# Fetching one row slot of seven tiles row by row from SyncE beside GpSimd's indirect gathers

## The chip, the cores and the metric

The kernel runs on one core of a Trainium2 chip. The metric is device time in microseconds (us) of one launch.

## The reference, cut to what matters

1,024 tokens (64 x 16) of 128 numbers pass through a masked projection, two delta-rule attention blocks with a feed-forward between them, and a product-key layer at the end. The change touches only this last layer:

```python
best_s, best_pos = jax.lax.top_k(all_scores, K)             # K = 8 for each of 8 heads: 64 slots a token
indices = jnp.take_along_axis(all_idx, best_pos, axis=-1)   # rows of a table of 16384
w_down = w_down_embed[indices]
w_up = w_up_embed[indices]
x = jnp.einsum('nd,nhkd->nhk', q_tok, w_down)
x = jax.nn.gelu(x)
vals = x * jax.nn.softmax(best_s, axis=-1)
out = jnp.einsum('nhk,nhkd->nd', vals, w_up)
```

So each token needs 64 rows of the two tables, at places that its own scores pick. The host lays the two tables side by side, so that one row of `table` is 256 floats (1 KB): the down half and the up half.

## The kernel before, in words

The first 130 us load the projection's weights (SyncE issues these loads, line 297), mask and multiply them, and bring the sum `h` back through DRAM as `h_tok`, with the token on the partition. From then on the work goes in 8 tiles (TILES) of 128 tokens. Every tile passes attention, feed-forward, attention, scores and top 8, and then the table layer with its 64 slots (SLOTS). A slot is one row for each of the 128 tokens.

The tiles overlap by a hand-written order, one list of calls for each engine: a prologue, and then `step(f, m, t, c, d)`, in which tile f is in its first attention, m in its second, t in the choice of rows, c in the table layer and d in its end. The order inside a step is fixed, so an engine that waits for one call holds up all calls behind it.

The names that the prediction uses:

- `idx_all` [128, 8, 64] holds the row numbers. VectorE (DVE) writes a tile's 64 at the end of `pair_numbers` (line 1002) and adds one to `idx_ready`. Tile 0 comes in two halves, so tile t is complete at `idx_ready` = t + 2.
- GpSimd (POOL), lines 318 to 333, issues one indirect gather for each slot, 512 in all. Each reads 128 row numbers and writes `rows_got[:, s, :]`, a view of `ring`. It signals `got[s // 8]`. Ahead of each quarter of a tile (16 slots, a chunk) it waits for `up_done`, since the slots are still read by the tile before: the last chunk waits until all 8 parts of that tile are used.
- `dot(t, m)` on VectorE (lines 1019 to 1029) waits for `got[m]` and multiplies the 8 slots of part m with the query. `cube`, ScalarE's `gelu`, and `gate` make the slot's weight `val`.
- `diagonals(t, m)` on ScalarE (line 467) spreads the weights of a part over 8 diagonal matrices. `up(t, m)` on TensorE (line 1665) multiplies them with the up halves and signals `up_done`.
- `finish(t)` (line 1096) adds the sum to `h_tok` and signals `out_ready`. SyncE (SP) then stores the tile (line 314). After line 310 this is all that SyncE does.

In `step`, VectorE's order is: `dot(c, 1)` to `dot(c, 4)`, `key_tops(t, ...)` with `finish(d)` among them, `dot(c, 5)`, `pair_numbers(t)` with t = c + 1, then `dot(c, 6)`, `dot(c, 7)`, `hand_over_query(t)` and `dot(t, 0)`. So the row numbers of tile c + 1 are written before `dot(c, 7)`, and the store of tile c comes in the middle of the next step.

Of the kernel before, what the change touches and what calls it, by code (L numbers as in the profile page):

```python
# [30 lines left out]
ALU = mybir.AluOpType  # L31
# [4 lines left out]
S, P = 16, 128  # L36
# [4 lines left out]
SLOTS = H * K  # L41
TILES = B * S // P
# [36 lines left out]
CHUNKS = 4  # L79
CS = SLOTS // CHUNKS  # L80
PARTS = 8
SP = SLOTS // PARTS
HALF_STEPS = 2 * (S // 4) + 12
GROUPS = ((0, 1), (1, 2), (2, 5), (5, TILES))
SEARCHED = (0, 2, 1, 3)
LAST = TILES - 1


def build(nc, weight, x_t, mask, packed, bias, rows, fconst, table, h_dram, out):
    with ExitStack() as ctx:  # L90
        def sb(name, shape, dt=F32):
            return ctx.enter_context(nc.sbuf_tensor(name, shape, dt))

        def sem(name):
            return ctx.enter_context(nc.semaphore(name))
# [14 lines left out]
        x_mem = sb("x_mem", [P, (GC + 1) * B])  # L110
        ring = sb("ring", [P, SLOTS * 2 * P])
        rows_got = ring[:, :].rearrange("p (s n) -> p s n", n=2 * P)
        w_rest = ring[:, RING * SLOT:RING * SLOT + S * P].rearrange("p (e q) -> p e q", e=S)

        def ring_slot(n):
# [75 lines left out]
        idx_all = sb("idx_all", [P, TILES, SLOTS], U32)  # L191
        q_now = sb("q_now", [P, P])
        prod = mask_mem[:, 0:SP * P].rearrange("p (s q) -> p s q", s=SP)
# [5 lines left out]
        diag = mask_mem[:, CS * P:2 * CS * P].rearrange("p (b s q) -> p b s q", b=2, s=SP)  # L199
# [5 lines left out]
        def bank(n, lo=0, hi=512):  # L205
            return ps[:, 512 * n + lo:512 * n + hi]
# [4 lines left out]
        def row_bank(k, lo, hi):  # L211
            return bank(SOLVE[0 if k < FIRST_ROWS else 1][0], lo, hi)

        UP = 7
# [30 lines left out]
                                     for name in (  # L245
# [18 lines left out]
        qh_ready, qh_moved, scores_ready = sem("qh_ready"), sem("qh_moved"), sem("scores_ready")  # L264
        top_shifted, top_exped, idx_ready = sem("top_shifted"), sem("top_exped"), sem("idx_ready")
        got = [sem(f"got{n}") for n in range(PARTS)]
        u_ready, th_ready, val_ready, diag_ready, up_done = (sem("u_ready"), sem("th_ready"), sem("val_ready"),
                                                             sem("diag_ready"), sem("up_done"))
        end_diag = sem("end_diag")
# [4 lines left out]
        def at(t, a_tile, n):  # L274

            return t * a_tile + n

        block = ctx.enter_context(nc.Block())


        @block.sync
        def _(sp):
            main = GC * P
            w_view = weight[:, 0:main, :].rearrange("(f j i) (p c) q -> f i p j (c q)", f=2, j=2, p=P)
            sp.dma_start(x_mem[:, 0:GC * B], x_t[0:main, :].rearrange("(p c) b -> p (c b)", p=P)).then_inc(x_landed, 16)
            sp.dma_start(x_mem[0:REST + 1, GC * B:(GC + 1) * B], x_t[main:G + 1, :]).then_inc(x_landed, 16)
            sp.dma_start(mask_mem[:, 0:main], mask[0:main, :].rearrange("(p c) q -> p (c q)", p=P)).then_inc(mask_landed, 16)
            sp.dma_start(mask_mem[0:REST, main:main + P], mask[main:G, :]).then_inc(mask_landed, 16)
            sp.dma_start(w_rest[0:REST, :, :], weight[:, main:G, :].rearrange("e p q -> p e q")).then_inc(rest_landed, 16)
            sp.dma_start(w_rest[REST:REST + 1, :, :], bias.unsqueeze(0)).then_inc(rest_landed, 16)  # L290
            for n in range(LOADS):
                f, i, grp = n // HALF_LOADS, n // WG % (S // 4), n % WG
                if n >= RING:
                    sp.wait_ge(w_used, n - RING + 1)
                slot, first = ring_slot(n).rearrange("p (j k) -> p j k", j=2), CG * P * grp
                if n < LOADS - 1:
                    sp.dma_start(slot, w_view[f, i, :, :, first:first + CG * P]).then_inc(w_landed[n % RING], 16)
                else:
                    middle = FIRST_CHUNKS * P
                    sp.dma_start(slot[:, :, 0:middle], w_view[f, i, :, :, first:first + middle]  # L300
                                 ).then_inc(w_landed[n % RING], 16)
                    sp.dma_start(slot[:, :, middle:CG * P], w_view[f, i, :, :, first + middle:first + CG * P]
                                 ).then_inc(end_landed, 16)

            h_view = h_dram.rearrange("b (f j i) q -> j b f (i q)", f=2, j=2)
            sp.wait_ge(h_copied, 2)
            for j in range(2):
                sp.dma_start(h_view[j], h_cols[B * j:B * (j + 1), :, :]).then_inc(h_stored, 16)
            sp.wait_ge(h_stored, 32)
            sp.dma_start(h_tok[:, :, :], h_dram.rearrange("(t a) e q -> (a e) t q", t=TILES)).then_inc(h_loaded, 16)  # L310
            out_view = out.rearrange("(t a) e q -> t (a e) q", t=TILES)
            for t in range(TILES):
                sp.wait_ge(out_ready, t + 1)
                sp.dma_start(out_view[t, :, :], h_tok[:, t, :]).then_inc(out_stored, 16)
            sp.wait_ge(out_stored, 16 * TILES)


        @block.gpsimd
        def _(pool):
            for t in range(TILES):  # L320
                for c in range(CHUNKS):
                    if c == 0:
                        pool.wait_ge(idx_ready, t + 2 if t > 0 else 1)
                    if t == 0 and c == CHUNKS // 2:
                        pool.wait_ge(idx_ready, 2)
                    if t > 0:
                        pool.wait_ge(up_done, at(t, PARTS, 2 * (c + 1) - PARTS))
                    for s in range(CS * c, CS * (c + 1)):
                        landed = got[0] if t == LAST and s >= SLOTS - SP // 2 else got[s // SP]
                        pool.indirect_dma_start(  # L330
                            out=rows_got[:, s, :], out_offset=None, in_=table,
                            in_offset=bass.IndirectOffsetOnAxis(ap=idx_all[:, t, s:s + 1], axis=0)
                        ).then_inc(landed, 16)
# [3 lines left out]
        def _(act):  # L337
# [132 lines left out]
            def last_gelu(n):  # L470
                first, end = PIECES[n]
                act.wait_ge(u_ready, at(LAST, CHUNKS, CHUNKS + n))
                nc.scalar.activation(th[:, first:end], g3[:, first:end], ACT.Tanh,
                                     scale=0.7978845608028654).then_inc(th_ready, 1)

            def last_diagonals(n):
                first, end = PIECES[n]
                act.wait_ge(val_ready, at(LAST, CHUNKS, CHUNKS + n))
                if n < 2:
# [211 lines left out]
        def _(dve):  # L691
            v = nc.vector
# [102 lines left out]
            for n in range(LOADS):  # L795
# [3 lines left out]
                for first, end in ((0, FIRST_CHUNKS), (FIRST_CHUNKS, CG)):  # L799
# [3 lines left out]
                    m = mask_mem[:, P * (CG * grp + first):P * (CG * grp + end)]  # L803
# [215 lines left out]
            def dot(t, m):  # L1019

                if m == 0:
                    dve.wait_ge(query_ready, t + 1)
                else:
                    dve.wait_ge(dotted, at(t, SLOTS, SP * m))
                dve.wait_ge(got[m], at(t, 16 * SP, 16 * SP))
                for k in range(SP):
                    s = SP * m + k
                    v.scalar_tensor_tensor(prod[:, k, :], rows_got[:, s, 0:P], 1.0, q_now[:, :], ALU.mult,  # L1028
                                           ALU.mult, accum_out=xd[:, s:s + 1]).then_inc(dotted, 1)

            def cube(t, c):
# [19 lines left out]
            def last_dots(n):  # L1051

                first, end = PIECES[n]
                dve.wait_ge(dotted, at(LAST, SLOTS, first))
                dve.wait_ge(got[(PARTS - 2, PARTS - 1, 0)[n]], (16 * SP * TILES, 16 * SP * LAST + 8 * SP, 16 * SP * TILES + 8 * SP)[n])
                for s in range(first, end):
                    v.scalar_tensor_tensor(prod[:, s % SP, :], rows_got[:, s, 0:P], 1.0, q_now[:, :], ALU.mult,
                                           ALU.mult, accum_out=xd[:, s:s + 1]).then_inc(dotted, 1)
# [384 lines left out]
        def _(pe):  # L1443
# [11 lines left out]
            mm = nc.tensor.matmul  # L1455
# [14 lines left out]
            for n in range(LOADS):  # L1470
                f, i, grp = n // HALF_LOADS, n // WG % (S // 4), n % WG
                w = ring_slot(n).rearrange("p (j c q) -> p j c q", j=2, c=CG)
                for k in range(CG):
# [4 lines left out]
                    c = CG * grp + k  # L1478
                    for j in range(2):
                        last = nc.tensor.matmul(bank(f)[B * j:B * (j + 1), P * i:P * (i + 1)], x_mem[:, B * c:B * (c + 1)],  # L1480
                                                w[:, j, k, :], start=False,
                                                stop=(i == S // 4 - 1 and c == GC - 1))
# [175 lines left out]
            def up(t, m):  # L1658

                pe.wait_ge(diag_ready, at(t, PARTS, m + 1))  # L1660
                if m == 0 and t > 0:
                    pe.wait_ge(out_ready, t)
                for k in range(SP):
                    s = SP * m + k
                    last = mm(bank(UP, 0, P), diag[:, m % 2, k, :], rows_got[:, s, P:2 * P],  # L1665
                              start=(s == 0), stop=(s == SLOTS - 1))
                last.then_inc(up_done, 1)

# [407 lines left out]
```

## Time and profile before

| | |
|---|---|
| time of 2 runs | 895.29 and 896.98 us, median 896.13 |
| profiled execution, its own time | 895.5 us |
| its span in the trace | 893.7 us |
| busy in the span | TensorE 654.7, VectorE 650.6, ScalarE 379.1, GpSimd 496.0 us |
| mean granted TensorE clock | 0.859 |

All durations in the text come from this one execution. Between its span and its own time lie 1.8 us. In the trace, SPq stands for DMA issues on SyncE's queue and POOL for GpSimd's gathers. A gather's busy time is shorter than the distance to the next one, since the sequencer needs some time ahead of each.

### The profile page before, as it was taken

How to read it: one execution, taken by the hardware profiler on the slowest of the kernel's cores; microseconds unless marked ns; L12 is line 12 of the kernel's file. 1: busy time of each engine (PE TensorE's matmuls, PEld its weight loads, DVE VectorE, ACT ScalarE, POOL GpSimd, SP SyncE). 2: the span in 40 equal slices, each digit the busy share in tenths (PEclk: the TensorE clock that was granted, in tenths of full speed). 3: DMA queues.
4: the chain of work that ended last, by engine and by line, in shares of the span. 5: the costliest groups of instructions: out<-in, count | busy, mean ns of one | idle time of the engine just before them, and what ended most of it. 6: DMA issues, size and time to landing. Idle time of an engine off the chain costs nothing.

```text
span 893.7 us, 15476 instructions
## 1 busy us (share of the span) xinstructions
PE 654.7 (73%) x4922; PEld 566.7 (63%) x4922; DVE 650.6 (73%) x2961; ACT 379.1 (42%) x1435; POOL 496.0 (55%) x516
## 2 busy tenths in 40 slices
PE   2877888789688878787887888789866867453227
PEld 1766776667567767666786777668656747353226
DVE  3899976877888997878788788787875765481323
ACT  0000016365356376445656555655462572151235
POOL 0000000000577777777777777777777777777774
PEclk9999999999797999788879988997988677676658
DMA  9999960000233333333333333333333333333332
GB/s 360 414 416 414 400 248 14 1 1 1 63 104 107 101 101 106 105 100 106 102 104 101 107 104 102 106 105 103 104 107 103 108 101 107 104 106 106 103 107 79
DMA packets 35116, 119.07 MB, mean 133 GB/s; under 512 B 8915, under 2 KB 11355, under 8 KB 34651
## 3 DMA queue, kind: packets, MB, share of 16 engines
q0 software_dynamic: 24576, 67.14, 26.1%
q1 hardware_dynamic: 9740, 46.38, 13.0%
q10 hardware_dynamic: 720, 4.57, 1.4%
q8 instruction: 39, 0.64, 0.3%
q14 instruction: 41, 0.34, 0.1%
HBM read 117.01 MB, written 1.05 MB: 132 GB/s over the span
## 4 chain that ended last, share of the span: by engine, by line
POOL 28%; PE 23%; DVE 21%; issue 12%; ACT 8%; DMA 7%; SPq 0%; POOLq 0%; PEldq 0%; DVEq 0%; PEld 0%; ACTq 0%
POOL ring L330 28%; DMA ring<-weight 5%; PE ps L1592 5%; PE ps L1665 5%; PE ps L1560 4%; DVE ring L804 3%; ACT mask_mem L467 2%; PE ps L1480 2%; PE ps L1654 2%; ACT eqk L392 2%; PE ps L1523 1%; DMA ring<-table,idx_all 1%; DMA ring<-bias 1%; DVE mask_mem L1028 1%; DVE besti L959 1%
## 5 line engine op out<-in xcount | busy, mean ns | idle before, releaser
L330 POOL DMA_INDIRECT ring<-table,idx_all x512 | 495.8, 968 | 389.5 <-DVE idx_all L1002 231.5
L1665 PE MATMUL ps<-ring,mask_mem 128*128 128x128 f32 x992 | 139.8, 305 | 59.5 <-ACT mask_mem L467 59.2
L467 ACT ACTIVATE mask_mem<-fc_sb,val 128x128 f32<-128x128 f32 x496 | 151.4, 405 | 72.7 <-DVE val L1049 53.1
L1665 PEld LDWEIGHTS ps<-ring,mask_mem 128*128 128x128 f32 x992 | 135.6, 220 | 64.3 <-ACT mask_mem L467 61.3
L1028 DVE SCALAR_TENSOR_TENSOR mask_mem<-ring,q_now 128x128 f32<-128x128 f32 x496 | 110.9, 288 | 85.6 <-DMA ring<-table,idx_all 85.3
L804 DVE TENSOR_TENSOR ring<-ring,mask_mem 128x1792 f32<-128x1792 f32 (+1 forms) x48 | 88.3, 1889 | 8.9 <-DMA ring<-weight 8.8
L1480 PE MATMUL ps<-ring,x_mem 128*64 128x128 f32 x1248 | 79.5, 284 | 19.3 <-DVE ring L804 19.3
L392 ACT ACTIVATE eqk<-ps,nmax 128x64 f32<-128x64 f32 x256 | 76.4, 340 | 35.6 <-DVE nmax L860 35.6
L1480 PEld LDWEIGHTS ps<-ring,x_mem 128*64 128x64 f32 x1248 | 70.8, 142 | 29.4 <-DVE ring L804 29.2
L1592 PEld LDWEIGHTS ps<-rhs_v,t8t 128*128 128x128 f32 x512 | 68.1, 208 | 27.0 <-issue 15.1
L1592 PE MATMUL ps<-rhs_v,t8t 128*128 128x128 f32 (+1 forms) x512 | 72.1, 292 | 17.1 <-DVE t8t L929 9.6
L392 ACT ACTIVATION_READ_ACCUMULATOR eqk<-ps,nmax 128x1 f32 x256 | 59.8, 234 | 0.0
L418 ACT ACTIVATE y<-ps 128x256 f32<-128x256 f32 x64 | 24.9, 392 | 70.0 <-PE ps L1592 69.5
L1560 PE MATMUL ps<-ekc_t,h_cols 128*128 128x256 f32 x128 | 45.2, 512 | 12.6 <-ACT ekc_t L406 11.8
L1560 PEld LDWEIGHTS ps<-ekc_t,h_cols 128*128 128x128 f32 x128 | 32.4, 267 | 20.1 <-issue 13.5
L1654 PE MATMUL ps<-mats,x_mem 64*128 64x128 f32 x256 | 38.1, 345 | 7.5 <-ACT x_mem L449 7.5
L1560 PE MATMUL ps<-eq_t,h_cols 128*128 128x256 f32 x128 | 40.5, 455 | 2.2 <-ACT eq_t L406 2.1
L1028 DVE DVE_READ_ACCUMULATOR mask_mem<-ring,q_now 128x1 f32 x496 | 40.5, 82 | 0.0
L1654 PEld LDWEIGHTS ps<-mats,x_mem 64*128 64x128 f32 x256 | 33.8, 242 | 10.1 <-ACT x_mem L449 8.8
L434 ACT ACTIVATE slabs<-ps 32x256 f32<-32x256 f32 x64 | 24.0, 375 | 30.3 <-PE ps L1560 28.1
L1626 PE MATMUL ps<-mats,x_mem 128*128 128x128 f32 x128 | 21.4, 319 | 20.1 <-ACT x_mem L438 20.1
L1581 PEld LDWEIGHTS ps<-near,fc_sb 128*128 128x128 f32 x224 | 30.4, 209 | 8.0 <-DVE near L910 4.6
(153 smaller groups left out, 1087.5 us busy)
## 6 DMA issues: line engine op xcount, KB each, us to landing
ring<-weight SPq DMA_DIRECT2D x23, 1664.0 KB, 11.0
ring<-table,idx_all POOLq DMA_INDIRECT x512, 2.8
mats<-packed ACTq DMA_DIRECT2D x1, 2820.0 KB, 14.9
mask_mem<-mask SPq DMA_DIRECT2D x1, 2496.0 KB
x_mem<-x_t SPq DMA_DIRECT2D x1, 1248.0 KB
ring<-weight SPq DMA_DIRECT2D x1, 896.0 KB, 9.0
mats<-packed ACTq DMA_DIRECT2D x1, 845.0 KB, 4.4
ring<-weight SPq DMA_DIRECT2D x1, 768.0 KB, 10.5
```

Of the source, the lines that this page charges most:

```text
L330: pool.indirect_dma_start(out=rows_got[:, s, :], out_offset=None, in_=table, in_offset=bass.IndirectOffsetOnAxis(ap=idx_all[:, t, s:s + 1] ...
L392: nc.scalar.activation(eqk[:, j, :], bank((KB, QB)[n], D * h, D * (h + 1)), ACT.Exp, bias=nmax[:, j:j + 1], accum_out=esum[:, j:j + 1]).th ...
L418: nc.scalar.activation(y[f][:, :, :], bank(SOLVE[f][n], 0, H // 2 * D), ACT.Copy).then_inc(moved_c[l][f], 1)
L467: last = nc.scalar.activation(diag[:, m % 2, k, :], ident, ACT.Copy, scale=val[:, s:s + 1])
L804: v.tensor_tensor(w, w, m.unsqueeze(1).broadcast_to([P, 2, P * (end - first)]), ALU.mult).then_inc(masked, 1)
L1028: v.scalar_tensor_tensor(prod[:, k, :], rows_got[:, s, 0:P], 1.0, q_now[:, :], ALU.mult, ALU.mult, accum_out=xd[:, s:s + 1]).then_inc(dott ...
L1480: last = nc.tensor.matmul(bank(f)[B * j:B * (j + 1), P * i:P * (i + 1)], x_mem[:, B * c:B * (c + 1)], w[:, j, k, :], start=False, stop=(i ...
L1560: last = mm(bank(SOLVE[g][n], 2 * P * i, 2 * P * (i + 1)), ek_t[:, pair, :], rhs[:, pair, :, :].rearrange("p f q -> p (f q)"), start=True, ...
L1581: last = mm(row_bank(k, ROW_AT[k], ROW_AT[k + 1]), select[:, k, :], near[:, :, k + 1:N8], start=True, stop=True)
L1592: last = mm(bank(SOLVE[g][n], D * i, D * (i + wide)), lhs[:, i, :], rhs[:, i:i + wide, :].rearrange("p h d -> p (h d)"), start=True, stop= ...
L1654: last = mm(bank(SCORE_BANK[n], P * i, P * (i + 1)), qh_t[D * c:D * (c + 1), h, :], mat("keys", h)[D * c:D * (c + 1), :], start=True, stop ...
L1665: last = mm(bank(UP, 0, P), diag[:, m % 2, k, :], rows_got[:, s, P:2 * P], start=(s == 0), stop=(s == SLOTS - 1))
```

## The change

SyncE, which had only the stores left to do, now fetches slot 63 of tiles 0 to 6. For each of the 128 partitions it loads that token's row number from `idx_all` into a register, works out the address, and issues a DMA of one 1 KB row of `table` to that partition of a new buffer `sp_rows` (two halves, by the parity of the tile). GpSimd leaves these seven slots out and issues 505 gathers. Tile 7 is gathered whole by GpSimd as before. The last `dot` and the last `up` of a tile read slot 63 from `sp_rows`, and the last `dot` also waits for `sp_got`, which counts all 128 rows of that tile.

```diff
+SP_SLOT = SLOTS - 1
...
+        sp_rows = sb("sp_rows", [P, 2, 2 * P])
...
+        sp_got = [sem(f"sp_got{n}") for n in range(2)]
...
+        def rows_of(t, s):
+
+            return sp_rows[:, t % 2, :] if s == SP_SLOT and t < LAST else rows_got[:, s, :]
...
+            def fetch_rows(t):
+
+                sp.wait_ge(idx_ready, t + 2)
+                if t > 1:
+                    sp.wait_ge(up_done, at(t - 1, PARTS, 0))
+                for p in range(P):
+                    row = nc.values_load(idx_all[p:p + 1, t, SP_SLOT:SP_SLOT + 1], engines=(mybir.EngineType.SP,),
+                                         min_val=0, max_val=table.shape[0] - 1,
+                                         skip_runtime_bounds_check_because="both halves of an index are below 128")
+                    sp.dma_start(sp_rows[p:p + 1, t % 2, :], table[bass.ds(row, 1), :]).then_inc(sp_got[t % 2], 16)
+
             out_view = out.rearrange("(t a) e q -> t (a e) q", t=TILES)
+            fetch_rows(0)
             for t in range(TILES):
+                if t + 1 < LAST:
+                    fetch_rows(t + 1)
                 sp.wait_ge(out_ready, t + 1)
                 sp.dma_start(out_view[t, :, :], h_tok[:, t, :]).then_inc(out_stored, 16)
...
-                    for s in range(CS * c, CS * (c + 1)):
+                    for s in range(CS * c, CS * (c + 1) if t == LAST or c < CHUNKS - 1 else SP_SLOT):
...
-                dve.wait_ge(got[m], at(t, 16 * SP, 16 * SP))
+                if m < PARTS - 1:
+                    dve.wait_ge(got[m], at(t, 16 * SP, 16 * SP))
+                else:
+                    dve.wait_ge(got[m], at(t, 16 * (SP - 1), 16 * (SP - 1)))
+                    dve.wait_ge(sp_got[t % 2], at(t // 2, 16 * P, 16 * P))
                 for k in range(SP):
                     s = SP * m + k
-                    v.scalar_tensor_tensor(prod[:, k, :], rows_got[:, s, 0:P], 1.0, q_now[:, :], ALU.mult,
+                    v.scalar_tensor_tensor(prod[:, k, :], rows_of(t, s)[:, 0:P], 1.0, q_now[:, :], ALU.mult,
...
-                    last = mm(bank(UP, 0, P), diag[:, m % 2, k, :], rows_got[:, s, P:2 * P],
+                    last = mm(bank(UP, 0, P), diag[:, m % 2, k, :], rows_of(t, s)[:, P:2 * P],
```

The same constant changes in `last_dots`, whose count of `got[7]` is now 7 slots a tile. On SyncE's queue, from the store of `h` to the end, before:

```order
L308 DMA h_dram<-h_cols 128x1x512 x2
L310 DMA h_tok<-h_dram 128x8x128
L314 DMA out<-h_tok 128x128 x8
L90 UNCONDITIONAL_BRANCH
```

And after, at the place where the first tile's rows begin (TENSOR_LOAD is the load of a row number into a register, ISA the two multiplications that make the address of it):

```order
L317 DMA h_tok<-h_dram 128x8x128
L324 TENSOR_LOAD idx_all
L327 ISA
L327 DMA sp_rows<-table 1x256
L324 TENSOR_LOAD idx_all
L327 ISA
L327 DMA sp_rows<-table 1x256
```

These three rows stand 896 times, 128 for each of 7 tiles. The store of tile 0 comes behind 256 of them, each of the stores of tiles 1 to 5 behind 128 more, and the last three together at the end.

On VectorE, the end of tile 6's dots before, with what each row waits for:

```order
L1028 SCALAR_TENSOR_TENSOR mask_mem,xd<-ring,q_now 128x128 [waits got7,dotted]
L1028 SCALAR_TENSOR_TENSOR mask_mem,xd<-ring,q_now 128x128 x7
L1103 COPY q_now<-normed_s 128x128 [waits norm_ready4,dotted]
L1036 TENSOR_TENSOR g_<-xd 128x16 [waits dotted]
L1038 TENSOR_SCALAR g_<-g_ 128x16 [waits cubed]
L1040 TENSOR_TENSOR g_<-g_,xd 128x16 [waits cubed]
```

And after:

```order
L1053 SCALAR_TENSOR_TENSOR mask_mem,xd<-ring,q_now 128x128 [waits sp_got0,got7,dotted]
L1053 SCALAR_TENSOR_TENSOR mask_mem,xd<-ring,q_now 128x128 x6
L1053 SCALAR_TENSOR_TENSOR mask_mem,xd<-sp_rows,q_now 128x128
L1128 COPY q_now<-normed_s 128x128 [waits norm_ready4,dotted]
L1061 TENSOR_TENSOR g_<-xd 128x16 [waits dotted]
L1063 TENSOR_SCALAR g_<-g_ 128x16 [waits cubed]
L1065 TENSOR_TENSOR g_<-g_,xd 128x16 [waits cubed]
```

The first of the eight dots now also waits for the tile's 128 fetched rows, and the eighth reads from `sp_rows`; nothing else on this engine moves.

## Rows read from the trace of the kernel before

**Rows 1.** Page: GpSimd's busy tenths in 40 slices; costliest group of instructions
```profile
POOL 0000000000577777777777777777777777777774
...
L330 POOL DMA_INDIRECT ring<-table,idx_all x512 | 495.8, 968 | 389.5 <-DVE idx_all L1002 231.5
```

**Rows 2.** Line 330 asked for alone: its gathers, and idle time before them
```profile
L330 POOL DMA_INDIRECT ring<-table,idx_all x512: 942/946/1477, 230.8 to 884.8; - x171
...
  DVE idx_all L1002: 231.5, 2
  issue: 152.3, 500
  PE ps L1665: 5.6, 10
...
DMA to landing us min/median/max: 2.7/2.8/3.8
```

**Rows 3.** Timeline of GpSimd, first gather, then two in a row: start, us, what, idle before
```profile
230.82 1.08 POOL L330 DMA_INDIRECT ring<-table,idx_all  x1 [230.37 <-DVE idx_all L1002]
...
284.36 0.95 POOL L330 DMA_INDIRECT ring<-table,idx_all  x1 [0.30 <-issue]
285.61 0.94 POOL L330 DMA_INDIRECT ring<-table,idx_all  x1 [0.30 <-issue]
```

**Rows 4.** Line 1002 in successive windows: when each tile's row numbers are written
```profile
L1002 DVE SCALAR_TENSOR_TENSOR idx_all<-half_i x2: 193/208/224, 251.9 to 310.8; 128x32 uint32<-128x32 f32 x1, 128x64 uint32<-128x64 f32 x1
L1002 DVE SCALAR_TENSOR_TENSOR idx_all<-half_i x1: 225/225/225, 395.3 to 395.3; 128x64 uint32<-128x64 f32 x1
L1002 DVE SCALAR_TENSOR_TENSOR idx_all<-half_i x1: 224/224/224, 477.8 to 477.8; 128x64 uint32<-128x64 f32 x1
L1002 DVE SCALAR_TENSOR_TENSOR idx_all<-half_i x1: 224/224/224, 560.1 to 560.1; 128x64 uint32<-128x64 f32 x1
L1002 DVE SCALAR_TENSOR_TENSOR idx_all<-half_i x2: 224/224/225, 642.1 to 720.3; 128x64 uint32<-128x64 f32 x2
L1002 DVE SCALAR_TENSOR_TENSOR idx_all<-half_i x1: 224/224/224, 799.6 to 799.6; 128x64 uint32<-128x64 f32 x1
```

**Rows 5.** Chain that ended last, its long pieces: last gather before the middle, first after
```profile
361.42 0.95 POOL ring L330
362.67 2.76 DMA ring<-table,idx_all
365.89 1.79 DVE mask_mem L1028 x16
...
637.52 0.96 POOL ring L330
```

**Rows 6.** Timeline of SyncE's queue: the first DMAs, issued without a wait
```profile
0.75 0.38 SPq L285 DMA_DIRECT2D x_mem<-x_t  x1
1.18 0.38 SPq L286 DMA_DIRECT2D x_mem<-x_t  x1
...
2.87 0.32 SPq L290 DMA_DIRECT2D ring<-bias  x1
3.23 5.95 SPq L297 DMA_DIRECT2D ring<-weight  x4
```

**Rows 7.** VectorE, the last eight dots of tile 6, and the weights' cube behind
```profile
807.13 0.29 DVE L1028 SCALAR_TENSOR_TENSOR mask_mem<-ring,q_now 128x128 f32<-128x128 f32 x1 [4.35 <-DMA ring<-table,idx_all]
...
809.51 0.18 DVE L1040 TENSOR_TENSOR g_<-g_,xd 128x16 f32<-128x16 f32 x1
```

**Rows 8.** Timeline near the end: one part's diagonals, the last chunk's wait, one part's matmuls
```profile
861.82 2.43 ACT L467 ACTIVATE mask_mem<-fc_sb,val 128x128 f32<-128x128 f32 x8
865.86 0.95 POOL L330 DMA_INDIRECT ring<-table,idx_all  x1 [0.30 <-PE ps L1665]
878.38 2.05 PE L1665 MATMUL ps<-ring,mask_mem 128*128 128x128 f32 x16
```

More of the change, by code:

```diff
@@ L1054, in last_dots @@
                 dve.wait_ge(dotted, at(LAST, SLOTS, first))
-                dve.wait_ge(got[(PARTS - 2, PARTS - 1, 0)[n]], (16 * SP * TILES, 16 * SP * LAST + 8 * SP, 16 * SP * TILES + 8 * SP)[n])
+                dve.wait_ge(got[(PARTS - 2, PARTS - 1, 0)[n]], (16 * SP * TILES, 16 * (SP - 1) * LAST + 8 * SP, 16 * SP * TILES + 8 * SP)[n])
                 for s in range(first, end):
```

## Prediction

> **What bounds the kernel now.** I read the page first, for the engine that is never let go. GpSimd begins at 230.8 us, and from there every slice shows 7 tenths until the end [rows 1]. That is a full engine, though it reads 7 and not 10: the 512 gathers are 0.968 us long on average, and ahead of nearly every one stand 0.30 us that wait for nothing, "issue" [rows 1 to 3]. Two gathers without a disturbance start 1.25 us apart [rows 3]; over the whole run it is (884.8 - 230.8) / 511 = 1.28 us [rows 2]. GpSimd waits for someone else 12 times [rows 2]: once for its start, 230.37 us [rows 3], and eleven times for 231.5 + 5.6 - 230.4 = 6.7 us together, of which 3.3 are the ordinary 0.30. So from 230.8 us on it has about 3 us of slack in 654.
>
> Second, the chain that ended last, for where this full engine decides the time. It follows gathers up to 361.42, then a landing and VectorE's dots, and comes back to a gather only at 637.52 [rows 5]. Between, it runs through the attention's compute. The times at which row numbers are written say the same: tile 2 at 395.3, tile 3 at 477.8, tile 4 at 560.1, tile 5 at 642.1, which is 82.5, 82.3 and 82.0 us apart [rows 4], and 64 gathers at 1.28 us are 81.9. Two paces of nearly one length lie side by side here, and the compute's is a hair longer. From tile 5 on the steps are lighter (720.3 and 799.6, 78.2 and 79.3 apart [rows 4]) and GpSimd alone decides.
>
> Third, SyncE. After the load of `h_tok` its list holds only eight stores. What matters is the window that a tile's 128 rows have there. They can't start before the tile's numbers are written, and `dot(t, 7)` needs them when GpSimd's last slots of the tile land, close to the moment at which the next tile's numbers are written. That is one period, 82 us. So SyncE keeps pace if one row costs no more than 82 / 128 = 0.64 us. **The whole prediction hangs on this one number**, which I call r.
>
> **What GpSimd gives back.** Seven gathers of 1.25 us are 8.75 us of a full engine. Not all of it reaches the end. In the middle stretch, compute's pace of 82.3 us stands, and a shorter GpSimd only waits longer for it. Slot 63 of tile 0 lies ahead of that stretch, and slot 63 of tiles 4, 5 and 6 lie behind its end at 637.52 (tile 4's last gathers are issued up to some 641). Those four count: 4 x 1.25 = 5.0 us. The bounds are 0, if compute takes their place at once, and 8.75. This is all that the change can bring: at most 1% of 895.5. A measurement of this kernel can tell about 2% from no change, so a success would read as no change.
>
> **What a row costs SyncE.** Three instructions, in order, 896 times.
>
> - The DMA. Without a wait SyncE's first six issues start at 0.75 and the seventh at 3.23 us: 2.48 / 6 = 0.413 us each, of which 0.32 to 0.38 is the issue itself [rows 6]. They move from 8 KB (0.32, then 0.04 until the next) to megabytes for about the same, so the size matters little. For a 1 KB row I take 0.40, with 0.33 and 0.50 as ends; the address from a register makes it no cheaper.
> - The two multiplications. The trace shows no such instruction. From below, the gap of 0.05 us between two issues on SyncE (1.13 to 1.18 [rows 6]); from above, the 0.30 in which GpSimd's sequencer prepares a gather [rows 3]. It is arithmetic in the sequencer without memory, nearest to the gap: 0.05.
> - The register load. Not in the trace either. From below, again an instruction slot, 0.05. From above, the gather's 0.95 us [rows 3], in which the engine reads 128 numbers from SBUF and makes 128 transfers of them. The load is nearer to this row in kind, as it must wait for an answer of the memory before the multiplications can begin, and much smaller in amount. A little over half: 0.55.
>
> So r = 0.40 + 0.05 + 0.55 = 1.00 us, with ends at 0.33 + 0.05 + 0.05 = 0.43 and 0.50 + 0.30 + 0.95 = 1.75. A tile's rows take SyncE 128 us, against a window of 82.
>
> The Trainium skill, "DMA: Bandwidth & Descriptors", section Latency and other measured facts, gives about 600 ns as the floor of a tensor load. By it the sum would be r = 1.05, and 45 us more at the end; no row here can show it. The same skill's "Runtime: NRT & Kernel Launch", Instruction fetch mechanics, puts a load at about 200 ns per register in bulk; by that r would be 0.65, at the very edge. The two disagree about the one term that decides.
>
> **Where it is paid.** `dot(t, 7)` is one call in VectorE's fixed list. Behind it stand the query's handover, the dots of the next tile, and the attention of two other tiles; TensorE and ScalarE wait for those. Nothing hides a late row. With r = 1.00:
>
> - SyncE starts at 251.9 + 0.2 = 252.1 us, when tile 0's second half of numbers is there [rows 4].
> - It is then never idle. Tile t + 1's numbers stand ahead of `dot(t, 7)` in VectorE's list, so they are ready when tile t's rows are all in. The store of tile t - 1, which sits between two fetches, is ready too, since `finish` comes in the middle of a step. So the last row of tile 6 is issued at 252.1 + 896 = 1148, and `dot(6, 7)` starts some 2 us later, at D = 1150. Before, that was 807.13 [rows 7].
> - From D to the end. Before, GpSimd's last 16 slots could start once `up(6, 7)` was through, and they began at about 865.9 [rows 8], long after. Now tile 7's first 48 slots have been gathered during the wait, and the last 16 wait for this: 2.6 us from the dot to the end of the cube [rows 7], 3.6 for the 16 dots of tile 7's parts 0 and 1 (8 of them 1.8), 0.5 for the gate, two parts of diagonals at 2.43 and one part of matmuls at 2.05 [rows 8], with small handovers 14 us. Then 15 gathers at 1.27, 19 us, and 893.7 - 884.8 = 8.9 us from the last gather to the end [rows 2]. Together 42 us.
>
> The span is 252.1 + 896 r + 2 + 42 = 296 + 896 r, and 1.8 us lie around it: time = 298 + 896 r, at r = 1.00 **1194 us**, 300 more than before. The 5 us of GpSimd are gone in it, since GpSimd is no longer the bound. This form holds where rows are late by enough for GpSimd to be ahead by 48 slots, near r = 1. For r just over 0.64 the last tile's numbers, not SyncE, start GpSimd's last tile: each tile then runs at 128 r, and the time is about 890 + 7 x (128 r - 82). That passes 914, which is 2% over before, at r = 0.67.
>
> The transfers themselves: 896 KB more in one queue while GpSimd's take 67 MB. If they slow the gathers, it is hidden behind SyncE.
>
> **Rivals.**
>
> 1. SyncE keeps pace (r up to 0.64, register load up to 0.19 us). For: the gap of 0.05 us between instructions shows how quick this sequencer is where nothing has to come back [rows 6]. Against: the load has to come back. Then 5.0 us are saved: 895.5 - 5.0 = 890.5 us. This is the other side, not slower, and it decides from r = 0.64 down. Better than 2% faster can't come of it, since 8.75 us is all there is.
> 2. The edge: r from 0.64 to 0.67. No measurable change either, between 890 and 914. With the skill's lower figure named above, the kernel would lie here.
> 3. The load is as long as a gather, 0.95 us, and r = 1.40: 298 + 1254 = 1552 us. For: the gather is the only row in which an issuing engine first reads row numbers. Against: it reads 128 of them and makes 128 transfers.
> 4. The queue fills. SyncE's first four big loads took 5.95 us together, against four times 0.41 [rows 6], so an issue can be held up by what is queued. Rows of 1 KB, one every us, drain far faster than those. If each were held by 0.2 us, r = 1.20 and 1373 us. This case counts with the third.
>
> **How the numbers follow.** SyncE as the bound with r between 0.67 and 1.2 (914 to 1373 us) gets 0.56, with r = 1.00 in it the likeliest. Slower still (rivals 3 and 4) gets 0.19. Rivals 1 and 2 together get 0.24, and 0.01 is left for faster by over 2%, through something that I don't see. So faster 0.01, same 0.24, slower 0.75. The range has to take in rivals 1 and 2, so it begins at 889. Above, it ends at r = 1.16, 1340 us, and leaves out the slow rivals and a little less than two tenths. The forecast's own range, r from 0.75 to 1.16, is 970 to 1340.
>
> **What would show it.** Right: SyncE's issues stand in an unbroken row from 252 us at a distance near 1.0 us, the waits for them end VectorE's idle time before `dot(t, 7)` by some 45 us a tile, and the row numbers are written 128 us apart. GpSimd's tenths fall from 7 to about 5 and its waits grow from 3 us to hundreds. Each step has its own mark: the three instructions' starts give load, multiplications and issue apart; the distance from the last `dot(6, 7)` to the end tests the 42 us. Wrong: rows at 0.64 us or less, SyncE idle between tiles, row numbers still 82 us apart in the middle. Then rival 1 holds, and the end shows whether 4 or 7 gathers were worth something.

## The result

The changed kernel took 1180.1 us (median of two runs, 1179.04 and 1181.15) against 896.13: ratio 1.316, 95% interval 1.313 to 1.319. The forecast was 1194. The profiled execution took 1181.15 us, with a span of 1179.4.

### The profile page after: what moved, and what is told of

Same layout as the page of the kernel before. It is cut to its first block, busy times and chain, and to the rows that moved or that the text cites. A ratio compares the mean times of both kernels' runs of the same rounds, so it can differ in the third digit from the quotient of the medians.

```text
span 1179.4 us, 19060 instructions
## 1 busy us (share of the span) xinstructions
PE 659.9 (56%) x4922; PEld 569.1 (48%) x4922; DVE 650.1 (55%) x2961; ACT 379.0 (32%) x1435; POOL 485.5 (41%) x509
## 3 DMA queue, kind: packets, MB, share of 16 engines
q1 hardware_dynamic: 11532, 47.30, 10.1%
## 4 chain that ended last, share of the span: by engine, by line
SPq 63%; issue 13%; DVE 9%; PE 8%; DMA 5%; ACT 2%; POOL 1%; POOLq 0%; PEldq 0%; DVEq 0%; PEld 0%; ACTq 0%
SPq L324 39%; SPq L327 24%; DMA ring<-weight 4%; DVE ring L825 3%; PE ps L1505 2%; PE ps L1617 1%; PE ps L1585 1%; DMA ring<-bias 1%; POOL ring L351 1%; ACT eqk L413 1%; PE ps L1690 1%; PE ps L1559 0%; DVE mask_mem L1053 0%; PE ps L1606 0%; PE ps L1548 0%
## 5 line engine op out<-in xcount | busy, mean ns | idle before, releaser
L351 POOL DMA_INDIRECT ring<-table,idx_all x505 | 485.3, 961 | 684.6 <-PE ps L1690 296.5
L1690 PE MATMUL ps<-ring,mask_mem 128*128 128x128 f32 x978 | 131.3, 295 | 81.1 <-ACT mask_mem L488 81.1
L1690 PEld LDWEIGHTS ps<-ring,mask_mem 128*128 128x128 f32 x978 | 126.7, 210 | 86.8 <-ACT mask_mem L488 83.2
L1606 PE MATMUL ps<-near,fc_sb 128*128 128x56 f32 (+6 forms) x224 | 37.8, 320 | 232.9 <-DVE near L931 232.1
L1606 PEld LDWEIGHTS ps<-near,fc_sb 128*128 128x128 f32 x224 | 36.1, 246 | 237.6 <-DVE near L931 235.2
L1617 PEld LDWEIGHTS ps<-rhs_v,t8t 128*128 128x128 f32 x512 | 65.1, 200 | 19.3 <-issue 8.4
L1617 PE MATMUL ps<-rhs_v,t8t 128*128 128x128 f32 (+1 forms) x512 | 68.4, 283 | 10.1 <-DVE t8t L950 4.3
L480 ACT ACTIVATE th<-g_ 128x16 f32<-128x16 f32 x31 | 6.9, 222 | 142.4 <-DVE g_ L1065 142.4
L1585 PE MATMUL ps<-eq_t,h_cols 128*128 128x256 f32 x128 | 45.3, 498 | 3.3 <-ACT eq_t L427 3.3
L1522 PE MATMUL ps<-fc_sb,mask_mem 128*128 128x128 f32 x16 | 5.4, 338 | 64.5 <-DVE mask_mem L875 61.1
```

The costliest lines, as they stand in the source:

```text
L351: pool.indirect_dma_start(out=rows_got[:, s, :], out_offset=None, in_=table, in_offset=bass.IndirectOffsetOnAxis(ap=idx_all[:, t, s:s + 1] ...
L1585: last = mm(bank(SOLVE[g][n], 2 * P * i, 2 * P * (i + 1)), ek_t[:, pair, :], rhs[:, pair, :, :].rearrange("p f q -> p (f q)"), start=True, ...
L1606: last = mm(row_bank(k, ROW_AT[k], ROW_AT[k + 1]), select[:, k, :], near[:, :, k + 1:N8], start=True, stop=True)
L1617: last = mm(bank(SOLVE[g][n], D * i, D * (i + wide)), lhs[:, i, :], rhs[:, i:i + wide, :].rearrange("p h d -> p (h d)"), start=True, stop= ...
L1690: last = mm(bank(UP, 0, P), diag[:, m % 2, k, :], rows_of(t, s)[:, P:2 * P], start=(s == 0), stop=(s == SLOTS - 1))
```

## The profile after

The page's busy tenths over 40 slices, where before GpSimd had an unbroken row of sevens [rows 1]:

```profile
DVE  5899587789800985078704871288207800662043
POOL 0000000077770167406750577046712772077725
```

From slice 12 on VectorE and GpSimd stop and start in the same rhythm, and so do TensorE and ScalarE. No compute engine and no gather queue is full any more, and the work in them is nearly the same as before: VectorE is busy for 650.1 us, before 650.6, and TensorE for 659.9, before 654.7. The mean granted TensorE clock fell from 0.859 to 0.773, but with 5.2 us more of work on TensorE that can't be where 286 us come from. Gaps at the same place on every engine suggest that one release is late for all of them. The page names it in the chain:

```profile
SPq L324 39%; SPq L327 24%; DMA ring<-weight 4%; DVE ring L825 3%; PE ps L1505 2%; PE ps L1617 1%; PE ps L1585 1%; DMA ring<-bias 1%; POOL ring L351 1%; ACT eqk L413 1%; PE ps L1690 1%; PE ps L1559 0%; DVE mask_mem L1053 0%; PE ps L1606 0%;
```

SyncE's queue has 63% of the span: 39 in the register load (line 324) and 24 in the issue with its arithmetic (line 327). The view of the waits says what VectorE's dots (line 1053) waited for, with the total in us, the number of waits and the longest:

```profile
DVE mask_mem L1053 <- DMA sp_rows<-table: 353.4, 7, 64.8
```

Seven waits, one for each tile that SyncE feeds, 50.5 us each on average. The same view of SyncE's queue shows how little that engine waited once it had begun: only for its first row numbers, and for the stores at the very end:

```profile
SPq L324 <- DVE idx_all L1023: 123.4, 1, 123.4
...
SPq L335 <- DVE h_tok L1114: 26.5, 1, 26.5
```

The times at which the row numbers of tiles 2 and 7 are written, to be held against 82 us apart before [rows 4]:

```profile
L1023 DVE SCALAR_TENSOR_TENSOR idx_all<-half_i x1: 225/225/225, 449.2 to 449.2; 128x64 uint32<-128x64 f32 x1
...
L1023 DVE SCALAR_TENSOR_TENSOR idx_all<-half_i x1: 225/225/225, 1066.8 to 1066.8; 128x64 uint32<-128x64 f32 x1
```

That is (1066.8 - 449.2) / 5 = 123.5 us on average, but the single distances run from 116.6 to 128.5 us, since the numbers are not written at the same place of every wait. The dots that wait for SyncE give the pace itself. Those of tile 0 start here, and those of tile 6 at 1134.81 (their row stands further down):

```profile
381.41 0.29 DVE L1053 SCALAR_TENSOR_TENSOR mask_mem<-ring,q_now 128x128 f32<-128x128 f32 x1 [58.55 <-DMA sp_rows<-table]
```

(1134.81 - 381.41) / 6 = 125.6 us a tile, which is 128 rows at 0.98 us. What a row is made of stands in the lines of SyncE, asked for one by one (duration min/median/max in ns, first and last start):

```profile
L324 SPq TENSOR_LOAD <-idx_all x896: 437/502/677, 255.5 to 1132.7; - x180
...
L327 SPq FUSED_REGOPS  x896: 37/37/51, 256.0 to 1133.3; - x180
L327 SPq MOVE sp_rows<-table x896: 29/29/38, 256.1 to 1133.3; - x180
L327 SPq DMA_DIRECT2D sp_rows<-table x896: 247/254/318, 256.2 to 1133.4; - x180
```

and in the chain inside one row (start, us, what), which goes on in the same way row after row:

```profile
299.99 0.50 SPq L324
300.49 0.03 issue
...
300.66 0.25 SPq L327
300.90 0.04 issue
```

Four instructions stand there where the prediction had three: 0.502 load, 0.037 arithmetic, 0.029 for a register move, 0.254 issue, together 0.822, and 0.03 to 0.04 us between each two. From the first issue to the last, (1133.4 - 256.2) / 895 = 0.980 us a row. Over half of it is the load.

## The experiments

All ratios are to runs of the kernel before on the same chip, with 95% intervals. A row of SyncE's that isn't fetched, or a slot that isn't, changes the numbers computed but no instruction of VectorE, ScalarE or TensorE. The one exception is a memset of `sp_rows` on VectorE (0.485 us, at the very start) in the versions with 80 and 96 rows.

**No rows at all (e1_no_rows).** What are seven gathers fewer worth, with nothing beside them?

```diff
-            fetch_rows(0)
...
-                if t + 1 < LAST:
-                    fetch_rows(t + 1)
...
-            return sp_rows[:, t % 2, :] if s == SP_SLOT and t < LAST else rows_got[:, s, :]
+            return rows_got[:, s - 1 if s == SP_SLOT and t < LAST else s, :]
...
-                    dve.wait_ge(sp_got[t % 2], at(t // 2, 16 * P, 16 * P))
```

> This kernel fetches nothing on SyncE; GpSimd still issues 505 gathers, and slot 63 of tiles 0 to 6 reads the rows of slot 62 a second time (so these tokens' slot 63 is left out and slot 62 counts with both weights). It shows what seven gathers fewer are worth with no cost beside them. By the prediction four of the seven reach the end, 4 x 1.25 = 5.0 us: ratio 0.994 (about 891 us). Rival: all seven reach it, 8.75 us, ratio 0.990. Rival: compute takes their place everywhere, ratio 1.000.

889.94 us, ratio 0.992, interval 0.989 to 0.995. That is 7.2 us, between 4.4 and 10.0: a gain is shown, and gathers that are worth nothing are excluded. The interval doesn't tell whether four or all seven of them reach the end. What the trace adds stands further down, under what GpSimd gives back.

**Fewer rows (rows80, rows96).** By the prediction nothing but SyncE's time per tile counts. The tokens whose rows aren't fetched are left without slot 63.

```diff
+SP_ROWS = 80
...
-                for p in range(P):
+                for p in range(SP_ROWS):
...
-                    dve.wait_ge(sp_got[t % 2], at(t // 2, 16 * P, 16 * P))
+                    dve.wait_ge(sp_got[t % 2], at(t // 2, 16 * SP_ROWS, 16 * SP_ROWS))
...
+            v.memset(sp_rows[:, :, :], 0.0).then_inc(setup_done, 1)
```

> As the changed kernel, but SyncE fetches only 80 of the 128 rows of each tile's slot 63 (the other 48 tokens get a row of zeros there, so their slot 63 is left out). Theory: SyncE's time per tile against the window of 82 us is all that matters. A row takes 0.98 us in the changed kernel, 80 take 78 us, so SyncE keeps pace: ratio 0.994 to 1.00, as with no rows at all. Rival: the single-row transfers or the added waits hurt by their number (queue, memory traffic, slower landings of the gathers); then 80/128 of the 284 us stay: about 1073 us, ratio 1.20.

> As the changed kernel, but with 96 of the 128 rows of each tile (the other 32 tokens' slot 63 is left out). Theory of the window: 96 x 0.98 = 94 us a tile, 12 over the window, so the row numbers are written some 94 us apart, SyncE has issued the rows of tile 6 by 255.5 + 659 = 914 us, and since GpSimd's last tile starts only with its numbers, the end is near 975 us, ratio 1.07 to 1.11. Rival, cost by the number of transfers: 75% of the 284 us, about 1109 us, ratio 1.24.

With 96 rows: 973.03 us, ratio 1.086 (1.081 to 1.090), where 975 was expected and the rival had 1109. VectorE waits for SyncE in all seven tiles. The first and the last of these waits:

```profile
350.22 0.29 DVE L1055 SCALAR_TENSOR_TENSOR mask_mem<-ring,q_now 128x128 f32<-128x128 f32 x1 [28.55 <-DMA sp_rows<-table]
...
916.81 0.29 DVE L1055 SCALAR_TENSOR_TENSOR mask_mem<-ring,q_now 128x128 f32<-128x128 f32 x1 [35.58 <-DMA sp_rows<-table]
```

(916.81 - 350.22) / 6 = 94.4 us a tile, for 96 rows at 0.98 us, which are 94.1. The time is set by rows times 0.98 against the step of 82 us, not by the number of transfers.

With 80 rows: 901.47 us, ratio 1.006 (1.003 to 1.008). The rival with 1073 is out, but "as with no rows" failed too. There is one wait for SyncE's rows in the whole trace:

```profile
334.17 0.29 DVE L1055 SCALAR_TENSOR_TENSOR mask_mem<-ring,q_now 128x128 f32<-128x128 f32 x1 [12.49 <-DMA sp_rows<-table]
...
L1025 DVE SCALAR_TENSOR_TENSOR idx_all<-half_i x1: 224/224/224, 402.4 to 402.4; 128x64 uint32<-128x64 f32 x1
L1025 DVE SCALAR_TENSOR_TENSOR idx_all<-half_i x1: 225/225/225, 484.5 to 484.5; 128x64 uint32<-128x64 f32 x1
```

It is at tile 0. VectorE was ready at 334.17 - 12.49 = 321.7 us, and SyncE had begun at 254.5 with that tile's numbers. Tile 0's window is 67 us, not 82: its dots come soon after its own numbers, as the prologue packs the steps closer. (The next expectation takes 59 us for it; the wait itself gives 67.) From there on the steps are 82.1 us apart as ever, but tile 2's numbers are 7 us late (402.4, against 395.3 [rows 4]). Part of that is won back: tile 7's numbers are 5.5 us late (805.1, against 799.6), and the span is 4.5 us longer. Held against the trace without any rows, whose span is 889.5 us, it is 8.7 us longer.

**Tile 0 left to GpSimd (rows80_from1).** This tests that reading.

```diff
-            return sp_rows[:, t % 2, :] if s == SP_SLOT and t < LAST else rows_got[:, s, :]
+            return sp_rows[:, t % 2, :] if s == SP_SLOT and 0 < t < LAST else rows_got[:, s, :]
...
-            fetch_rows(0)
...
-                    for s in range(CS * c, CS * (c + 1) if t == LAST or c < CHUNKS - 1 else SP_SLOT):
+                    for s in range(CS * c, CS * (c + 1) if t in (0, LAST) or c < CHUNKS - 1 else SP_SLOT):
```

> With 80 rows a tile the kernel was 1.006 of before where 0.994 was expected. Its trace has one wait for SyncE's rows, 12.5 us at tile 0, and the row numbers come 7 us late from tile 2 on, with no further loss. Reading: tile 0's window is not 82 us, since its numbers are complete only at 254 us and its last dots stand at 313 us, 59 us. Here SyncE fetches 80 rows of tiles 1 to 6 alone, GpSimd gathers tile 0 whole (506 gathers; 48 tokens' slot 63 of six tiles is left out). If the first window is the cause, nothing waits for SyncE and the ratio is 0.992 to 0.997. Rival: 78 us is too close to 82 in every tile, or the transfers cost something by their number: ratio 1.000 to 1.006 again.

893.90 us, ratio 0.997 (0.995 to 0.999), and no wait for `sp_rows` in the trace. The loss was the first window alone. 78 us a tile hold in all other tiles, where the period is 76 to 82 us, though only just in tile 6: there SyncE issued its last row 2.2 us before VectorE was ready for it.

**One load for four rows (load4).** Is it the load, or the transfers?

```diff
-                    row = nc.values_load(idx_all[p:p + 1, t, SP_SLOT:SP_SLOT + 1], engines=(mybir.EngineType.SP,),
+                    if p % 4 == 0:
+                        row = nc.values_load(idx_all[p:p + 1, t, SP_SLOT:SP_SLOT + 1], engines=(mybir.EngineType.SP,),
```

> As the changed kernel with all 128 single-row transfers a tile, but SyncE loads a row number (and works out its address) only for every fourth partition and uses it for four (so three of four tokens get a neighbour's row in slot 63). Theory: the register load is the term that breaks the window. Without three of four loads a row takes 0.29 for the issue, 0.06 for the register move before it and a quarter of 0.62, about 0.50 us, so 64 us a tile: SyncE keeps pace, ratio 0.994 to 1.00. Rival: the 896 transfers are the cost, whatever computes their address: the time stays near 1180 us, ratio 1.3.

892.99 us, ratio 0.996 (0.994 to 0.998), with all 896 transfers and seven gathers fewer, and no wait of VectorE for `sp_rows`. The issues in a window of the trace:

```profile
L328 SPq DMA_DIRECT2D sp_rows<-table x152: 217/218/319, 255.1 to 329.3; - x152
```

That is 0.49 us a row. So 287 us, all of the loss and a little more, hang on three of every four loads, with the arithmetic that goes with them, and not on the transfers.

**Eight or sixteen numbers in a load (batch8, batch8_from1, batch16_from1).** The same result as before, computed whole, at a price that fits the window. The load of several values used here reads them from one partition, so the tile's numbers are moved there first. The edit, as in batch8_from1 (batch8 counts the two semaphores one tile further):

```diff
+                sp.dma_start(idx_dram[t, :].rearrange("(p o) -> p o", o=1), idx_all[:, t, SP_SLOT:SP_SLOT + 1]).then_inc(h_stored, 16)
+                sp.wait_ge(h_stored, 32 + 16 * t)
+                sp.dma_start(idx_row[0:1, :], idx_dram[t:t + 1, :]).then_inc(h_loaded, 16)
+                sp.wait_ge(h_loaded, 16 + 16 * t)
...
-                for p in range(P):
-                    row = nc.values_load(idx_all[p:p + 1, t, SP_SLOT:SP_SLOT + 1], engines=(mybir.EngineType.SP,),
+                for p in range(0, P, LOADED):
+                    _, rows = nc.values_load_multi_w_load_instructions(
+                        idx_row[0:1, p:p + LOADED], engines=(mybir.EngineType.SP,), min_val=0, max_val=table.shape[0] - 1,
```

> All 128 rows of tiles 0 to 6, complete output. Here SyncE first moves the tile's 128 row numbers through DRAM into one partition (two DMAs, some 4 us a tile), and then one register load takes eight of them. Without its load a row costs 0.48 us (0.037 arithmetic, 0.029 move, 0.254 issue and four gaps of 0.04). If a load of eight is one trip to memory like a load of one (0.5 to 0.8 us), a row is 0.55 to 0.58 and a tile 74 to 78 us: only tile 0 is late, as with 80 rows, ratio 0.998 to 1.01. Rival: a load costs by the number of its values, 0.5 us each: nothing is gained, about 1200 us, ratio 1.33. Between: 0.2 us for each value, 0.68 us a row and 91 us a tile, ratio 1.06 to 1.08.

> As the one before, complete output, but tile 0 is left to GpSimd whole (506 gathers). If one load of eight costs about as much as a load of one and tile 0's short window is the only loss, nothing waits for SyncE: ratio 0.992 to 0.998, the first version faster than before. Rival: 74 to 78 us and the 4 us of the two moves do not fit in 82 together: VectorE waits a few us in each tile, ratio 1.00 to 1.03.

> As the one before with sixteen numbers a load. One trip for sixteen: 0.52 us a row, 67 us and the moves 71 us a tile, ratio 0.992 to 0.998, no wait for SyncE at all. Rival, a cost by the value: the row costs the same as with eight, and the time too.

| | us | ratio | interval |
|---|---|---|---|
| batch8, tiles 0 to 6 | 903.37 | 1.0065 | 1.004 to 1.009 |
| batch8_from1, tiles 1 to 6 | 893.80 | 0.997 | 0.9945 to 0.999 |
| batch16_from1, tiles 1 to 6 | 893.97 | 0.996 | 0.994 to 0.998 |

The loads of eight, from batch8, and of sixteen, from batch16_from1:

```profile
L331 SPq TENSOR_LOAD <-idx_row x112: 687/781/940, 270.0 to 810.3; - x112
```

```profile
L331 SPq TENSOR_LOAD <-idx_row x48: 1132/1229/1362, 325.2 to 791.9; - x48
```

One value costs 0.502 us, eight 0.781, sixteen 1.229: 0.04 to 0.06 for each further one. The 128 issues of a tile then take 66 us with eight and 62 us with sixteen. One estimate of mine was poor: I gave the two moves 4 us a tile. In batch8 SyncE waits for them seven times each,

```profile
SPq L326 <- DMA idx_dram<-idx_all: 56.7, 7, 8.5
...
SPq L331 <- DMA idx_row<-idx_dram: 24.4, 7, 4.4
```

which is (56.7 + 24.4) / 7 = 11.6 us a tile. In batch8_from1 some 80 to 81 us lie between the numbers of a tile and its last issue, which fits in the steps of 82 us. It doesn't fit in tile 6, where the steps are lighter: its last row was issued 84.5 us after its numbers, VectorE was ready after 83.3, and the trace has a wait of 3.0 us for SyncE. The expectation that nothing would wait missed there. In tile 0 the rows don't fit either, and batch8 waits 12.2 us there.

**What SyncE's fetch costs the others (no_rows_from1, rows_unread, batch16_again).** The first leaves out the fetch, as e1_no_rows, for six tiles. The second adds the fetch of batch16_from1 to a kernel in which GpSimd gathers all 512 slots, and all dots read those:

```diff
-            return sp_rows[:, t % 2, :] if s == SP_SLOT and t < LAST else rows_got[:, s, :]
+            return rows_got[:, s, :]
...
+            for n in range(2):
+                sp.wait_ge(sp_got[n], 3 * 16 * P)
```

> The bound on the best that six gathers fewer can bring: 506 gathers, nothing fetched by SyncE, slot 63 of tiles 1 to 6 reads slot 62's rows again (slot 63 of these tiles is left out). With seven fewer the ratio was 0.992 (0.989 to 0.995), with SyncE's fetch beside 0.996 to 0.997. If SyncE's fetch is free once it keeps pace, this is equal to the version with sixteen numbers a load, run beside it: both 0.994 to 0.997. Rival: the fetch itself takes 2 to 4 us back; then this kernel is 0.990 to 0.993 and the other 0.996.

> All 512 gathers by GpSimd and all dots from them, complete output; SyncE fetches the rows of tiles 1 to 6 beside, sixteen numbers a load, and nothing but the program's end waits for them. It shows what SyncE's loads and 768 single-row transfers cost the other engines. If they are free: ratio 0.999 to 1.001. Rival, they take 2 to 4 us by slowing gathers or memory: ratio 1.002 to 1.005.

> The same kernel as the one with sixteen numbers a load and tile 0 left to GpSimd, once more, on the same chip as the two beside it. Ratio 0.994 to 0.998 as before.

No rows: 894.01 us, ratio 0.9965 (0.995 to 0.998). Rows unread: 896.69, ratio 0.9995 (0.997 to 1.0015). The version with sixteen numbers again: 893.29, ratio 0.996 (0.9945 to 0.998). The three agree with one account: the fetch, while it keeps pace, costs nothing that these runs can measure (at most 1.4 us by the interval of rows_unread), and the times with six gathers fewer are 3 to 4 us shorter with the fetch or without it. batch8_from1 and batch16_from1 are thus faster than both kernels, by 0.3 to 0.4% of the kernel before.

## Why the prediction came out as it did

*GpSimd was the full engine, and SyncE becomes the bound.* Shown. The chain gives SyncE 63%, and rows96 and load4 move the time by SyncE's microseconds per tile: by the number of rows in the one, by the loads with their arithmetic in the other.

*The price of a row, r = 1.00.* Measured 0.980, and its parts are off in both directions: load 0.502 for 0.55, issue 0.254 for 0.40, arithmetic 0.037 for 0.05. On the other side I had left out a register move of 0.029 and the gaps: four of them, 0.980 - 0.822 = 0.158. My issue price of 0.413 came from the distance between two issues and so held a gap, and it was read from large transfers; the single rows were issued in 0.254. The six first issues were not all 0.32 to 0.38 us long either: of the three that [rows 6] leaves out, two took 0.47 and 0.30. These errors cancelled to 0.02. That is luck, and for 896 rows it is still 18 us.

*The register load.* The bracket of 0.05 to 0.95 held, and the choice near its middle was the one real risk. The Trainium skill's "DMA: Bandwidth & Descriptors", section Latency and other measured facts, has about 600 ns as the floor; the measured median of 0.502 us lies below it. The Trainium skill's "Runtime: NRT & Kernel Launch", section Instruction fetch mechanics, has about 200 ns per register; that is below a single load here and above the price of each further value, 0.04 to 0.06 us. The measurements decide. The upper bound was taken from a gather with "128 transfers", though the page counts 24,576 packets for 512 gathers, which are 48 each; the bound held all the same.

*The sum.* It was 296 + 896 r = 1192 for the span, and the span was 1179.4. By its terms: start at 255.5 for 252.1 (the first half of tile 0's numbers, before any fetch, is as late in this execution), rows 878 for 896, landing 1.4 for 2, and from `dot(6, 7)` at 1134.81 to the end 44.6 for 42. Of the last, the wait until GpSimd's last chunk was 15.7 for 14. Here are `dot(6, 7)` and the first gather of the last chunk, with the wait as the last column:

```profile
1134.81 0.29 DVE L1053 SCALAR_TENSOR_TENSOR mask_mem<-ring,q_now 128x128 f32<-128x128 f32 x1 [64.83 <-DMA sp_rows<-table]
```

```profile
1150.49 0.94 POOL L351 DMA_INDIRECT ring<-table,idx_all  x1 [19.70 <-PE ps L1690]
```

*The window of 82 us, and the break-even at r = 0.64.* This step was wrong for tile 0. I took the period between two tiles' numbers as every tile's window. The first tile has only some 67 us, so the edge for the change as written is lower, near (67.2 - 1.5) / 128 = 0.51 us a row, with 1.5 us for the landing: rows80, at 78 us a tile, should have been as fast as no rows at all (0.992) and was at 1.006, while load4, at 0.49 us a row, had no wait. At r = 0.98 this was invisible, since SyncE was then late in every tile and the sum starts from its first row. Rival 1 as I put it (saved gathers from r = 0.64 down) would have missed by its sign near the edge. For the tiles behind, 82 us is not the window either. In load4, where VectorE never waits for SyncE, the last dots of tiles 1 to 4 were ready 98 to 101 us after the tile's own numbers, those of tile 5 after 89.8 and of tile 6 after 83.4. But SyncE takes the tiles one behind the other, so the period of 82 us still limits it: rows96, at 94 us a tile, would fit in 98 and yet waited in every tile, 94.4 us apart. The 82 was thus right as a pace, for another reason than the one I gave.

*What GpSimd gives back.* Predicted 5.0 us, from four gathers of seven. Measured 7.2 (4.4 to 10.0) for seven gathers, and 3.1 (1.5 to 4.7) for the six without tile 0's, of which by the same count three should reach the end, 3.8 us. Both intervals take in the forecast. The traces cut finer, if one counts from the numbers of a tile and so leaves out the first 250 us, whose length differs between executions: the second half of tile 0's numbers stands at 251.9 to 257.6 us. In no_rows_from1, with a span of 891.1 us, the numbers of tiles 1 and 2 and then of tile 5 are written here:

```profile
L1020 DVE SCALAR_TENSOR_TENSOR idx_all<-half_i x2: 225/225/225, 315.3 to 398.0; 128x64 uint32<-128x64 f32 x2
...
L1020 DVE SCALAR_TENSOR_TENSOR idx_all<-half_i x1: 226/226/226, 643.2 to 643.2; 128x64 uint32<-128x64 f32 x1
```

From tile 5's numbers to the end it is 247.9 us, against 893.7 - 642.1 = 251.6 before [rows 4]: 3.7 us from the gathers of tiles 4, 5 and 6, where 3.75 were predicted. Of the eight other traces with fewer gathers in which SyncE is late once at most, six lie within 0.3 us of it, and rows80 and batch16_again gained 1.9 and 2.1. From tile 1's numbers to tile 5's it is 327.9 us, against 642.05 - 310.82 = 331.2 before, and rows_unread, with all 512 gathers, has 331.3. e1_no_rows has 328.7. So without a fetch the middle gave back 2.5 and 3.3 us where the prediction had nothing; with a fetch beside it (load4, rows80_from1, batch8_from1, batch16_from1 and batch16_again) it gave 0 to 0.9. That the gathers of the middle are worth nothing is therefore not confirmed. Each of these is a single execution, and why the difference doesn't show in the total times stays open.

*The marks.* VectorE's waits were 50.5 us a tile instead of some 45, but not evenly: 58.6 at tile 0, 40.1 to 44.8 at tiles 1 to 4, and 58.6 and 64.8 at tiles 5 and 6. In the middle that is the predicted difference, 125.6 - 82 = 43.6. Tile 0 has more because its window is shorter, and tiles 5 and 6 because the steps there are lighter: before, the one up to tile 6's last dots held waits for gathers of 0.5, 4.5, 7.9, 4.0 and 4.4 us, and in their place VectorE now waits for SyncE. The row numbers came 123.5 us apart on average instead of 128. GpSimd's busy share fell to 0.51 from its first gather on, the predicted 5 tenths, and its waits grew by hundreds of us. Rivals 3 and 4 are out: the longest load is 0.677 us, the longest issue 0.318.

## What to carry to other kernels

An idle queue is no free worker: ask what one item costs on it, how many items a period has, and whether the product fits the shortest window, which here was that of the first tile, and then the shortest period. Moving work off a full engine gains only what the next bound leaves; here 0.3 to 0.4%, against 32% lost if the helper is late, because every late item stops a fixed list. If most of the helper's price is a load that costs little more for several values, as here, take several in one load before giving up on it. When errors in the parts cancel, as in the price of a row here, only the parts themselves tell.

## What the hardware showed that I had not expected

A register load from SBUF on SyncE takes 0.502 us for one value, but 0.781 for eight and 1.229 for sixteen. A 1 KB transfer whose address is in a register is issued in 0.22 to 0.25 us, faster than the 0.30 to 0.47 of this kernel's first six loads. It puts two packets in the queue (11,532 in place of 9,740 for 896 rows). The transfers didn't disturb the gathers: these had 25.6% and 25.8% of the 16 DMA engines' span in rows80 and load4, and 26.1% before. In the five runs that also move the row numbers through DRAM, the gathers' packets took 29.7 to 30.1%, though rows_unread is no slower for it. 128 numbers of 4 bytes moved from 128 partitions to DRAM and back to one took 11.6 us of waiting, far above the 1.5 to 2.1 us in which a tile's 64 KB store landed. Why is open.
